# Attention over a graph on one core: all eight key blocks of a tile turned by VectorE and moved in two halves

## The chip, the core and the metric

One core of a Trainium2 chip runs the kernel. The metric is device time in microseconds, the median of the runs shown; lower is better.

## The reference, cut to what matters

4096 nodes with 256 features. Queries come from `masked_x`, keys and values from `x`; `adj` is a 4096 x 4096 mask. Beside the local scores, every node has one score for a global node (`gQ @ gK.T`) and one for itself (`es`), each with a value row of its own.

```python
local_scores = lQ @ lK.T * scale
local_scores = jnp.where(adj_matrix, local_scores, jnp.float32(-1000000000.0))
max_score = jnp.maximum(jnp.max(local_scores, axis=1, keepdims=True), jnp.maximum(global_scores, es))
le = jnp.exp(local_scores - max_score)
ge = jnp.exp(global_scores - max_score)
ee = jnp.exp(es - max_score)
denom = jnp.sum(le, axis=-1, keepdims=True) + ge + ee
res = le / denom @ lV + ge / denom * gV + ee / denom * eV
x_recon = jnp.maximum(res, masked_x)
```

The output is the layer norm of `x + x_recon`.

## The kernel before, in words

**Tiles and slots.** A first stage (to about 67 us) makes keys and values for all nodes and keeps them in SBUF, each number as a high and a low part. Then 32 tiles of 128 query nodes run, in pairs: `par` is the place in a pair, t = 2 i + par. A tile has eight blocks of 512 keys, and every engine's list is written out by hand in eight slots j = 0 to 7 for one tile, in which work of several tiles stands side by side. Each engine runs its own list in order, and semaphores tie the lists together. The first pair and the last two are straight code, the others a loop.

**TensorE** (`slot`, line 395 on). In slot j: the scores of block j of tile t (`scores`: three passes by two feature chunks, six matmuls of 512 columns, lines 393 to 395); in slots 3 and 4 four transposes of a 128 x 128 square (`transpose_weights`, line 528), for blocks 0 and 1 of the tile before; then the values of one block (`weigh_values`: four times one matmul of 512 and one of 256 columns, lines 541 and 543), four slots behind the scores, so that slot 4 has block 0 of the tile before. Slot 4 also has the own-node product (`self_values`, six matmuls of 258 columns); slot 2 of every second tile transposes `masked_x` of the next pair. Scores wait until VectorE has masked the block two before (there are two PSUM banks for them); values wait for the low half of their block, `pt_ready`.

**VectorE.** For a block: `mask_scores` (line 802) adds the bias to the scores and takes their maximum; `weights_lo` (841) makes the low half `pt_lo` of the turned probabilities. For a tile: `row_max` (810), the three turns of `turn_squares` (834: two blocks each, all 32 x 32 squares transposed), `split_masked_x` (684, 686), the own-node term (`add_self_bias`, 818, which copies it out of PSUM to `ev`), and `finish`: the sum of the exponentials and its reciprocal, the values with the global and the own-node term (852 to 862), reconstruction and addition of x (867, 870), moments (873, 876), y (880). `finish` of tile t stands in slots 4 to 7 of tile t + 2.

**ScalarE.** `exps` (630) in four pieces of two blocks, in the order 1, 2, 3, 0; `keep` (639) copies the four squares on the diagonal; `weights_hi` (649) makes the high half `pt_hi`, three slots behind.

**SyncE** issues every transfer from one queue. `move` (291): after all three turns, twelve transfers inside SBUF put the other squares of blocks 2 to 7 where their transposes belong (32 partitions by two runs of 384 numbers each). Then the reload of `adj_in` for the tile after next, of `m_in` in every second tile, of `fin_in` (309, 310; waits until the tile before has added x), and the store of y.

**GpSimd** makes the bias from `adj_in` in four pieces (352), each as soon as its part of `score` is free again, and the inverse deviation (360, 363).

## Time and profile before

| | |
|---|---|
| median of 3 runs | 859.45 us (858.65 to 859.89) |
| profiled execution, its span | 857.9 us |
| outside its span, against the median | 1.55 us |
| TensorE busy, matmuls | 841.6 us, 98% of the span |
| VectorE busy | 644.8 us, 75% |
| ScalarE busy | 432.5 us, 50% |
| GpSimd busy | 169.2 us, 20% |
| transfers inside SBUF by `move` | 372 of 96 KB each |
| mean clock granted to TensorE | 0.997 of full speed |

Busy time of TensorE is modelled to the end of each matmul, and matmuls overlap: the start of one to the start of the next is what a matmul costs in a stream. The same holds, less strongly, for VectorE and ScalarE, whose short steps begin before the one ahead has quite ended. An interval from start to start is therefore used wherever two steps follow each other.

### The profile page before, as it was taken

Reading aid. Unit: us, or ns where it says so; the run is one execution under the profiler, and the core shown is the slowest. Engines: PE = TensorE matmul, PEld = TensorE weight load, DVE = VectorE, ACT = ScalarE, POOL = GpSimd, SP = SyncE. Lnnn points to the kernel's source line nnn. Section 1 sums busy time; section 2 is a strip of 40 time slices with the busy share of each in tenths; the row PEclk is TensorE's granted clock in tenths of the full one; section 3 lists DMA queues with packets and bytes.
Section 4 is the critical chain, followed back from the end, with each engine's and each line's share of the span. In section 5 each row is a group of like instructions: output and inputs, shape, how many; then the busy total and the mean of one; then the engine's idle time right before and its main releaser. Section 6 shows DMA issues by size and latency. Waiting matters only on the chain.

```text
span 857.9 us, 14934 instructions
## 1 busy us (share of the span) xinstructions
PE 841.6 (98%) x4512; PEld 716.9 (84%) x4512; DVE 644.8 (75%) x1359; ACT 432.5 (50%) x717; POOL 169.2 (20%) x200
## 2 busy tenths in 40 slices
PE   7999899999999999999999999999999999999996
PEld 5997788888888888888888888888888888888885
DVE  4777677777887777777887777777877777778765
ACT  2542545555554445555554445555544455555542
POOL 0004021222211221221212221221212211222200
PEclk9999999999999999999999999999999999999998
DMA  7211343332323343332323333432324343432220
GB/s 215 75 47 62 93 105 99 98 98 72 92 76 96 98 104 98 98 97 66 91 77 102 98 104 89 107 84 74 92 76 109 98 104 86 110 76 76 58 56 25
DMA packets 59391, 76.77 MB, mean 89 GB/s; under 512 B 8816, under 2 KB 55280, under 8 KB 59376
## 3 DMA queue, kind: packets, MB, share of 16 engines
q1 hardware_dynamic: 59376, 76.58, 33.8%
q8 instruction: 8, 0.13, 0.1%
q14 instruction: 7, 0.06, 0.0%
HBM read 35.78 MB, written 4.19 MB: 47 GB/s over the span
## 4 chain that ended last, share of the span: by engine, by line
PE 95%; DMA 1%; SPq 1%; DVE 1%; ACT 0%; issue 0%; POOLq 0%; POOL 0%; DVEq 0%
PE ps L541 27%; PE ps L395 16%; PE ps L393 16%; PE ps L394 16%; PE ps L543 14%; PE ps L528 3%; DMA x_in<-in_x_dram 1%; SPq L291 1%; PE ps L429 1%; PE ps L411 1%; DVE turned L834 0%; ACT score L630 0%; DMA score<-turned 0%; DVE pt_lo L841 0%; ACT pt_hi L649 0%
## 5 line engine op out<-in xcount | busy, mean ns | idle before, releaser
L541 PE MATMUL ps<-val,pt_hi 128*128 128x512 f32 x1024 | 377.2, 401 | 1.1 <-DVE pt_lo L841 1.1
L543 PE MATMUL ps<-val,pt_lo 128*128 128x256 f32 x1024 | 287.3, 281 | 0.0
L802 DVE CUSTOM_DVE_ANT_0 score<-ps,score 128x512 f32<-128x512 f32 x256 | 176.4, 690 | 107.3 <-PE ps L395 98.1
L649 ACT ACTIVATE pt_hi<-score 128x512 fp32r<-128x512 f32 x186 | 116.7, 628 | 249.5 <-PE ps L543 224.2
L541 PEld LDWEIGHTS ps<-val,pt_hi 128*128 128x128 f32 x1024 | 192.7, 188 | 44.2 <-DVE pt_lo L841 2.7
L352 POOL TENSOR_SCALAR score<-adj_in 128x1024 f32<-128x1024 uint8 x128 | 134.5, 1051 | 437.7 <-DVE pt_lo L841 236.6
L393 PE MATMUL ps<-kt_hi,mt_hi 128*128 128x512 f32 x512 | 203.9, 398 | 2.1 <-DVE ev L802 2.1
L395 PE MATMUL ps<-kt_hi,mt_lo 128*128 128x512 f32 x512 | 203.3, 397 | 0.0
L394 PE MATMUL ps<-kt_lo,mt_hi 128*128 128x512 f32 x512 | 201.7, 394 | 0.0
L543 PEld LDWEIGHTS ps<-val,pt_lo 128*128 128x128 f32 x1024 | 192.7, 188 | 7.6
L841 DVE TENSOR_TENSOR pt_lo<-score,pt_hi 128x512 fp32r<-128x512 f32 x186 | 126.8, 682 | 30.0 <-ACT pt_hi L649 29.7
L630 ACT ACTIVATE score<-score,neg_max 128x1024 f32<-128x1024 f32 x128 | 145.4, 1138 | 0.0
L393 PEld LDWEIGHTS ps<-kt_hi,mt_hi 128*128 128x128 f32 x512 | 97.1, 190 | 23.2 <-DVE ev L802 2.3
L395 PEld LDWEIGHTS ps<-kt_hi,mt_lo 128*128 128x128 f32 x512 | 96.2, 188 | 22.6
L834 DVE STREAM_TRANSPOSE turned<-score 128x1024 f32<-128x1024 f32 x93 | 108.3, 1215 | 0.3 <-ACT score L630 0.3
L394 PEld LDWEIGHTS ps<-kt_lo,mt_hi 128*128 128x128 f32 x512 | 96.5, 188 | 12.7
L639 ACT ACTIVATE score<-turned 32x768 f32<-32x768 f32 x124 | 104.1, 840 | 2.5 <-DVE turned L834 0.2
L649 ACT ACTIVATE pt_hi<-ps 128x512 fp32r<-128x512 f32 x70 | 41.9, 599 | 110.1 <-PE ps L528 109.8
L841 DVE TENSOR_TENSOR pt_lo<-ps,pt_hi 128x512 fp32r<-128x512 f32 x70 | 48.4, 691 | 23.3 <-ACT pt_hi L649 23.3
L360 POOL TENSOR_SCALAR var_eps<-mean_var 128x1 f32<-128x1 f32 x32 | 6.6, 206 | 245.0 <-DVE mean_var L876 245.0
L528 PEld LDWEIGHTS ps<-ident,score 128*128 128x128 f32 x280 | 34.7, 140 | 8.6
L528 PE MATMUL ps<-ident,score 128*128 128x128 f32 x280 | 41.9, 272 | 0.0
(88 smaller groups left out, 618.9 us busy)
## 6 DMA issues: line engine op xcount, KB each, us to landing
score<-turned SPq DMA_DIRECT2D x372, 96.0 KB, 2.2
adj_in<-in_adj_dram SPq DMA_DIRECT2D x32, 512.0 KB, 3.4
m_in<-in_L_gnn_masked_x_dram SPq DMA_DIRECT2D x16, 256.0 KB, 3.5
x_in<-in_x_dram SPq DMA_DIRECT2D x8, 512.0 KB, 4.1
fin_in<-in_L_gnn_masked_x_dram SPq DMA_DIRECT2D x32, 128.0 KB, 2.1
fin_in<-in_x_dram SPq DMA_DIRECT2D x32, 128.0 KB, 2.1
out_dram<-y SPq DMA_DIRECT2D x32, 128.0 KB, 1.7
raw_wlq<-in_L_gnn_Wlq_dram SPq DMA_DIRECT2D x1, 256.0 KB, 2.9
```

The lines of the kernel that those rows point to most:

```text
L352: gp.tensor_scalar(score[par][:, cols], adj_in[par][:, cols], -1.0, MASKED, ALU.add, ALU.mult).then_inc(bias_ready, 1)
L393: pe.matmul(o, w_hi, m_hi, start=start, stop=False, skip_group_check=True)
L394: pe.matmul(o, w_hi, m_lo, start=False, stop=False, skip_group_check=True)
L395: return pe.matmul(o, w_lo, m_hi, start=False, stop=stop, skip_group_check=True)
L541: pe.matmul(ps[:, O_BANK + par, :], pt_hi[g % 2][:, w], val[:, chunk, :], start=(chunk == 0), stop=False, skip_group_check=True)
L543: last = pe.matmul(ps[:, O_BANK + par, 0:D], pt_lo[g % 2][:, w], val[:, chunk, 0:D], start=False, stop=(chunk == N // P - 1), skip_group_c ...
L630: act.activation(score[par][:, cols], score[par][:, cols], ACT.Exp, bias=neg_max[par][:], accum_out=parts[par][:, piece:piece + 1]).then_i ...
L639: act.activation(squares(par)[rows, :, a], turned[rows, a], ACT.Copy).then_inc(kept, 1)
L649: act.activation(by_squares(pt_hi[g % 2][:]), transposed(par, g, g < stayed(i, par)), ACT.Copy).then_inc(pt_hi_ready, 1)
L802: dve.tensor_tensor_reduce(mine, ps[:, S_BANK + j % 2, :], mine, 1.0, LOWEST, ALU.add, ALU.max, ev[par][:, D + 2 + j:D + 3 + j]).then_inc( ...
L834: dve.transpose(squares_out.rearrange("p b k q -> p k b q"), score[par][:, piece_keys(piece)].rearrange("p (k b q) -> p k b q", b=QUADS, q ...
L841: dve.tensor_tensor(by_squares(pt_lo[g % 2][:]), transposed(par, g, g < stayed(i, par)), by_squares(pt_hi[g % 2][:].bitcast(F32)), ALU.sub ...
```

## The change

All four pieces (eight blocks) of a tile are turned by VectorE, one in each of slots 0 to 3, ahead of that slot's mask. The exponentials run in the order 0, 1, 2, 3. The moves go out in two halves, each of twelve transfers over two pieces (32 partitions by two runs of 256 numbers), with a semaphore for each half; SyncE's list has the first half, half a reload of `adj_in`, the reload of `fin_in` (which waits for the addition of x of three tiles back, now in slot 4), the second half, and the rest. TensorE transposes only tile 31, all eight blocks, into the banks of the scores. Splits trail the scores by five slots, values by six. The own-node product moves to slot 6 and alternates between two PSUM banks, where it stays until `own_part` reads it; VectorE copies out two columns only (`top_of_others`). GpSimd scales the global value row and the own-node bias and adds them (`shared_part`, three steps). Moments and y of a tile move a tile later, to slots 4 and 5; the value sums stand in slot 6, the reconstruction in slot 7. There is one `adj_in`, loaded in halves. The one-off global key moves one slot back, and the second pair is straight code too.

```diff
-MOVED = 6
-STAYED = BLOCKS - MOVED
-MOVED_KEYS = MOVED * KEYS
-MOVED_PIECES = PIECES - EDGES.index(STAYED)
-PIECE_ORDER = ((1, 2, 3), (0,))
 HALVES = 2
-HALF = MOVED // HALVES
+HALF = PIECES // HALVES
+RUN = N // PIECES // QUADS
 MOVES = 16 * QUADS * (QUADS - 1)
+SPLIT_LAG = 5
+VALUE_LAG = 6
 SCALE = D ** -0.5
 MASKED = 1.0e9
 LOWEST = -3.0e38
 EPS = 1.0e-5
 
 
-S_BANK, T_BANK, O_BANK, M_BANK, E_BANK = 0, 2, 4, 6, 7
+S_BANK, T_BANK, O_BANK, M_BANK = 0, 0, 4, 6
+E_BANK = (3, 7)
...
+def behind(i, par, j, lag):
+
+    return back(i, par, 1 if j >= lag else 2) + ((j - lag) % BLOCKS,)
...
-        turned = sb("turned", [P, QUADS, HALVES, HALF * SUB, B], F32)
+        turned = sb("turned", [P, PIECES, QUADS, RUN], F32)
...
+            return score[par][:].rearrange("p (s a r) -> p s a r", s=PIECES, a=QUADS)
...
+            def load_adj(t, h):
+                cols = slice(h * N // HALVES, (h + 1) * N // HALVES)
+                sp.dma_start(adj_in[:, cols], adj_tiles[t][:, cols]).then_inc(adj_loaded[h], 16)
+
+            for h in range(HALVES):
+                load_adj(0, h)
...
+            def move(i, par, h):
+
+                sp.wait_ge(turned_ready, PIECES * (2 * i + par) + HALF * (h + 1))
                 for shift in range(1, QUADS):
                     for a in range(QUADS):
                         b = (a + shift) % QUADS
-                        sp.dma_start(squares(par)[b * B:(b + 1) * B, :, a],
-                                     turned[a * B:(a + 1) * B, b]).then_inc(moved[par], 16)
+                        sp.dma_start(squares(par)[b * B:(b + 1) * B, half(h), a],
+                                     turned[a * B:(a + 1) * B, half(h), b]).then_inc(moved[par][h], 16)
+
+            def next_adj(i, par, h):
+                t = 2 * i + par
+                if exists(i) and (par == 0 or exists(i + 1)):
+                    sp.wait_ge(bias_ready, PIECES * t + HALF * (h + 1))
+                    keep_apart(sp)
+                    load_adj(t + 1, h)
...
+                pi, ppar = back(i, par, 1)
+                fi, fpar = back(i, par, 2)
+                oi, opar = back(i, par, 3)
+                if exists(pi) and not is_last(pi, ppar):
+                    move(pi, ppar, 0)
+                next_adj(i, par, 0)
+                if exists(fi):
+                    if isinstance(i, int) and t == 2:
                         sp.wait_ge(prep_dve, PREP_DVE)
-                    at_least(sp, fin_used, t - 1)
-                    sp.dma_start(fin_in[:, 0, :], m_tiles[t - 1]).then_inc(fin_loaded, 16)
-                    sp.dma_start(fin_in[:, 1, :], x_tiles[t - 1]).then_inc(fin_loaded, 16)
-                if exists(i - 1):
-                    sp.wait_ge(y_ready, t - 1)
-                    sp.dma_start(out_tiles[t - 2], y[:]).then_inc(out_stored, 16)
-
-            for i in range(1):
+                    at_least(sp, fin_used, t - 2)
+                    sp.dma_start(fin_in[:, 0, :], m_tiles[t - 2]).then_inc(fin_loaded, 16)
+                    sp.dma_start(fin_in[:, 1, :], x_tiles[t - 2]).then_inc(fin_loaded, 16)
+                if exists(pi) and not is_last(pi, ppar):
+                    move(pi, ppar, 1)
+                next_adj(i, par, 1)
+                if par == 0 and exists(i) and exists(i + 1):
+                    sp.wait_ge(mt_ready, i + 1)
+                    sp.dma_start(m_in[:], m_pairs[i + 1]).then_inc(m_loaded, 16)
+                if exists(oi):
+                    sp.wait_ge(y_ready, t - 2)
+                    sp.dma_start(out_tiles[t - 3], y[:]).then_inc(out_stored, 16)
...
+                    gp.wait_ge(adj_loaded[piece // HALF], 16 * (t + 1))
...
+                    gp.wait_ge(pt_ready, BLOCKS * (t - 2) + EDGES[piece + 1])
...
+            def shared_part(i, par):
+
+                t = 2 * i + par
+                gp.wait_ge(ge_ready, t + 1)
+                at_least(gp, own_ready, t)
+                keep_apart(gp)
+                gp.tensor_scalar(by_gv[:], gv[:], parts[par][:, PIECES:PIECES + 1], None,
+                                 ALU.mult).then_inc(gv_scaled, 1)
+                gp.tensor_scalar(by_bev[:], bev_all[:], parts[par][:, PIECES + 1:PIECES + 2], None,
+                                 ALU.mult).then_inc(bev_scaled, 1)
+                gp.wait_ge(gv_scaled, t + 1)
+                gp.wait_ge(bev_scaled, t + 1)
+                keep_apart(gp)
+                gp.tensor_tensor(by_gv[:], by_gv[:], by_bev[:], ALU.add).then_inc(shared_ready, 1)
...
+                pi, ppar = back(i, par, 1)
+                fi, fpar = back(i, par, 3)
+                if exists(i):
+                    bias(i, par, 1)
+                    bias(i, par, 2)
+                if exists(pi):
+                    shared_part(pi, ppar)
+                if exists(i):
+                    bias(i, par, 3)
                 if exists(fi):
                     inverse_deviation(fi, fpar)
                 if exists(ni):
-                    for piece in range(PIECES - MOVED_PIECES, PIECES):
-                        bias(ni, npar, piece)
-
-            for piece in range(PIECES):
-                bias(0, 0, piece)
-            tile(0, 0)
-            tile(0, 1)
-            with gp.Fori(1, PAIRS - 1) as i:
+                    bias(ni, npar, 0)
...
@@ -558,15 +577,15 @@
             def slot(i, par, j):
                 if exists(i):
                     scores(i, par, j)
-                ti, tpar = back(i, par, 1 if j >= 3 else 2)
-                if exists(ti) and (j - 3) % BLOCKS < stayed(ti, tpar):
-                    transpose_weights(ti, tpar, (j - 3) % BLOCKS)
-                vi, vpar = back(i, par, 1 if j >= 4 else 2)
+                ti, tpar, g = behind(i, par, j, SPLIT_LAG)
+                if exists(ti) and is_last(ti, tpar):
+                    transpose_weights(ti, tpar, g)
+                vi, vpar, g = behind(i, par, j, VALUE_LAG)
                 if exists(vi):
-                    weigh_values(vi, vpar, (j - 4) % BLOCKS)
+                    weigh_values(vi, vpar, g)
                 if isinstance(i, int) and i == 0 and par == 0:
                     global_key(j)
-                if j == 4 and exists(i):
+                if j == 6 and exists(i):
                     self_values(i, par)
                 if par == 1 and j == 2 and exists(i) and exists(i + 1):
...
                     rows = slice(a * B, (a + 1) * B)
-                    act.activation(squares(par)[rows, :, a], turned[rows, a], ACT.Copy).then_inc(kept, 1)
+                    act.activation(squares(par)[rows, half(h), a], turned[rows, half(h), a],
+                                   ACT.Copy).then_inc(kept, 1)
 
...
+                gi, gpar, g = behind(i, par, j, SPLIT_LAG)
+                if exists(pi) and j == 0:
+                    exps(pi, ppar, 0)
+                if exists(gi):
+                    weights_hi(gi, gpar, g)
+                if exists(pi) and j < PIECES - 1:
+                    exps(pi, ppar, j + 1)
+                if exists(pi) and not is_last(pi, ppar) and j in (2, 4):
+                    keep(pi, ppar, (j - 2) // 2)
...
+            def top_of_others(i, par):
 
                 t = 2 * i + par
                 dve.wait_ge(e_ready, t + 1)
...
+                at_least(dve, ge_ready, t - 1)
+                dve.tensor_copy(tops[par][:, 0:2], ps[:, E_BANK[par], D:D + 2]).then_inc(e_copied, 1)
+
+            def own_part(i, par):
+
+                t = 2 * i + par
+                dve.wait_ge(shared_ready, t + 1)
+                dve.scalar_tensor_tensor(own[:], ps[:, E_BANK[par], 0:D], parts[par][:, PIECES + 1:PIECES + 2],
+                                         by_gv[:], ALU.mult, ALU.add).then_inc(own_ready, 1)
+
+            def turn_squares(i, par, piece):
...
+                t = 2 * i + par
+                dve.wait_ge(exp_ready, PIECES * t + piece + 1)
+                h, within = divmod(piece, HALF)
+                if within == 0:
+                    at_least(dve, kept, QUADS * (HALVES * (t - 1) + h + 1))
...
+            def add_values(i, par):
...
+                dve.wait_ge(pv_done, BLOCKS * (t + 1))
+                dve.wait_ge(own_ready, t + 1)
+                dve.tensor_tensor(acc[:], o[:, 0:D], own[:], ALU.add).then_inc(o_added, 1)
+                dve.wait_ge(o_added, t + 1)
+                dve.tensor_tensor(acc[:], o[:, D:2 * D], acc[:], ALU.add).then_inc(o_used, 1)
...
+                if exists(pi) and not is_last(pi, ppar) and j < PIECES:
+                    turn_squares(pi, ppar, j)
+                if j == BLOCKS - 1:
+                    if exists(gi):
+                        weights_lo(gi, gpar, g)
+                    if exists(i):
+                        top_of_others(i, par)
+                        mask_scores(i, par, j)
                         row_max(i, par)
-                if exists(ti) and not comes_first:
-                    weights_lo(ti, tpar, (j - 3) % BLOCKS)
-                if j == 6 and exists(i):
-                    add_self_bias(i, par)
-                fi, fpar = back(i, par, 2)
-                if exists(fi):
-                    finish(fi, fpar, j)
+                else:
+                    if exists(i):
+                        mask_scores(i, par, j)
+                    if exists(gi):
+                        weights_lo(gi, gpar, g)
+                if j == 4 and exists(ni):
+                    moments(ni, npar)
+                if j == 5:
+                    if exists(i) and par == 1 and exists(i + 1):
+                        split_masked_x(i + 1, 0)
+                    if exists(i) and par == 0 and not (isinstance(i, int) and i == 0):
+                        split_masked_x(i, 1)
+                    if exists(ni):
+                        normalise(ni, npar)
+                if j == 6 and exists(ai):
+                    add_values(ai, apar)
+                if j == 7:
+                    if exists(ai):
+                        reconstruct(ai, apar)
+                    if exists(pi):
+                        own_part(pi, ppar)
```

## Rows read from the trace of the kernel before

**Rows 1.** The page's first line: the span.

```profile
span 857.9 us, 14934 instructions
```

**Rows 2.** The page's chain that ended last, shares by line.

```profile
PE ps L541 27%; PE ps L395 16%; PE ps L393 16%; PE ps L394 16%; PE ps L543 14%; PE ps L528 3%; DMA x_in<-in_x_dram 1%; SPq L291 1%; PE ps L429 1%; PE ps L411 1%; DVE turned L834 0%; ACT score L630 0%; DMA score<-turned 0%; DVE pt_lo L841 0%; ACT pt_hi L649 0%
```

**Rows 3.** Stages: two tiles; busy us (instructions) by engine, clock, DMA share, GB/s.

```profile
390.54:438.96 48.42, 48.42 (x258) 41.16 (x257) 37.58 (x83) 25.51 (x42) 10.53 (x12) 1.00 0.35 92
```

**Rows 4.** TensorE's timeline over three slots: start us, us, engine, line, operation.

```profile
399.34 0.39 PE L393 MATMUL ps<-kt_hi,mt_hi 128*128 128x512 f32 x1
...
402.14 0.39 PE L393 MATMUL ps<-kt_hi,mt_hi 128*128 128x512 f32 x1
...
405.38 0.39 PE L393 MATMUL ps<-kt_hi,mt_hi 128*128 128x512 f32 x1
...
408.63 0.28 PE L393 MATMUL ps<-we_hi,mt_hi 128*128 128x258 f32 x1
...
409.36 0.41 PE L393 MATMUL ps<-kt_hi,mt_hi 128*128 128x512 f32 x1
```

**Rows 5.** VectorE's timeline, the same tile; in brackets idle time before, and its releaser.

```profile
396.17 3.49 DVE L834 STREAM_TRANSPOSE turned<-score 128x1024 f32<-128x1024 f32 x3
...
400.15 0.68 DVE L802 CUSTOM_DVE_ANT_0 score<-ps,score 128x512 f32<-128x512 f32 x1
...
401.36 0.69 DVE L802 CUSTOM_DVE_ANT_0 score<-ps,score 128x512 f32<-128x512 f32 x1
...
408.74 0.15 DVE L852 TENSOR_REDUCE den<-parts 128x1 f32<-128x6 f32 x1
...
409.88 0.68 DVE L841 TENSOR_TENSOR pt_lo<-score,pt_hi 128x512 fp32r<-128x512 f32 x1
...
411.07 0.69 DVE L802 CUSTOM_DVE_ANT_0 score<-ps,score 128x512 f32<-128x512 f32 x1 [0.51 <-PE ps L395]
...
416.65 0.69 DVE L802 CUSTOM_DVE_ANT_0 score<-ps,score 128x512 f32<-128x512 f32 x1
...
417.39 0.16 DVE L810 TENSOR_REDUCE neg_max<-ev 128x1 f32<-128x10 f32 x1
```

**Rows 6.** First tiles, timelines of VectorE, SyncE's queue and TensorE, by start.

```profile
81.39 0.16 DVE L810 TENSOR_REDUCE neg_max<-ev 128x1 f32<-128x10 f32 x1
...
83.05 3.51 DVE L834 STREAM_TRANSPOSE turned<-score 128x1024 f32<-128x1024 f32 x3 [0.27 <-ACT score L630]
...
86.59 9.03 SPq L291 DMA_DIRECT2D score<-turned  x12
...
87.21 0.50 PE L393 MATMUL ps<-kt_hi,mt_hi 128*128 128x512 f32 x1 [2.05 <-DVE ev L802]
...
97.88 0.69 DVE L841 TENSOR_TENSOR pt_lo<-score,pt_hi 128x512 fp32r<-128x512 f32 x1 [5.28 <-ACT pt_hi L649]
...
98.63 0.49 PE L541 MATMUL ps<-val,pt_hi 128*128 128x512 f32 x1 [0.59 <-DVE pt_lo L841]
...
100.14 0.39 PE L393 MATMUL ps<-kt_hi,mt_hi 128*128 128x512 f32 x1
```

**Rows 7.** SyncE's queue in a steady tile: one group of twelve moves.

```profile
399.68 7.68 SPq L291 DMA_DIRECT2D score<-turned  x12
```

**Rows 8.** Line 880: instructions; duration ns least/median/most, first and last start.

```profile
L880 DVE TENSOR_SCALAR y<-acc,mean_var,rstd x32: 403/696/990, 126.7 to 855.3; 128x256 f32<-128x256 f32 x32
```

**Rows 9.** The end, timelines of ScalarE and VectorE.

```profile
831.55 0.61 ACT L649 ACTIVATE pt_hi<-score 128x512 fp32r<-128x512 f32 x1
...
833.20 0.62 ACT L649 ACTIVATE pt_hi<-score 128x512 fp32r<-128x512 f32 x1
...
851.14 0.48 DVE L856 SCALAR_TENSOR_TENSOR acc<-gv,parts,ps 128x256 f32<-128x256 f32 x1 [1.50 <-PE ps L543]
...
853.16 0.42 DVE L870 TENSOR_TENSOR acc<-acc,fin_in 128x256 f32<-128x256 f32 x1
...
855.35 0.41 DVE L880 TENSOR_SCALAR y<-acc,mean_var,rstd 128x256 f32<-128x256 f32 x1 [1.02 <-POOL rstd L363]
```

More of the change, by code:

```diff
@@ L201, in gnn_resnorm @@
         turned_ready = sem("turned_ready")
-        moved = [sem(f"moved{k}") for k in range(2)]
+        moved = [[sem(f"moved{k}_{h}") for h in range(HALVES)] for k in range(2)]
         kept = sem("kept")
@@ L579, in _ @@
             pair(0)
-            with pe.Fori(1, PAIRS - 1) as i:
+            pair(1)
+            with pe.Fori(2, PAIRS - 1) as i:
                 pair(i)
@@ L668, in _ @@
             pair(0)
-            with act.Fori(1, PAIRS - 1) as i:
+            pair(1)
+            with act.Fori(2, PAIRS - 1) as i:
                 pair(i)
@@ L916, in _ @@
             pair(0)
-            with dve.Fori(1, PAIRS - 1) as i:
+            pair(1)
+            with dve.Fori(2, PAIRS - 1) as i:
                 pair(i)
@@ L920, in _ @@
             pair(PAIRS)
+            for j in range(BLOCKS):
+                slot(PAIRS + 1, 0, j)
 DVE_WT = 2
```

255 lines of the change are left out of this document (95 added, 160 removed).

## Prediction, made before the changed kernel was run

> **What bounds the kernel now.** I read four views: the chain that ended last, the stages, then the timelines of TensorE and VectorE over one tile. The profiled execution's span is 857.9 us [rows 1]; the median of the three runs shown is 859.45, so 1.55 us lie around the span, and I add them back at the end. The chain [rows 2] is TensorE almost alone: scores (lines 393 to 395), values (541, 543), and 3% for line 528, the transposes that the change takes away. Over two tiles TensorE is busy for all of 48.42 us [rows 3], 24.21 a tile, while VectorE is busy for 37.58. So in the steady part nothing is worth anything unless it shortens TensorE's own list.
>
> **What the list costs.** A tile is eight slots. In the TensorE timeline [rows 4] a slot without transposes goes from 399.34 to 402.14, 2.80 us, one with four transposes from 402.14 to 405.38, 3.24. The four transposes cost **0.44 us** although each is far longer by itself: they overlap. The own-node product costs 409.36 - 408.63 = 0.73. Scores and values of a slot have 3072 columns each, so 1.40 us each.
>
> The Trainium skill, "TensorE: Matmul & The Clock Gate", Part 4, puts a transpose at about 275 ns in a kernel. Eight of these a tile in series would be 2.2 us a tile, and by that the change would bring about 68 us; the two timeline rows show 0.88 a tile, and the measurement decides.
>
> **Transposes removed.** Tiles 0 to 30 lose two groups of four each; tile 31 keeps its eight groups. Tiles 1 to 30: 60 x 0.44 = **26.4 us off**. Tile 0's two groups lie in the fill, below. A tile becomes 24.21 - 0.88 = 23.33.
>
> **Does something else become late?** I count in us from a tile's first scores: slot j begins at 2.80 j, slot 7 at 20.33 (own-node product in slot 6), the next tile at 23.13 (0.4 more every second tile, for the transposes of masked_x, which only adds room). Four places:
>
> (a) *The tile boundary.* The first turn of a tile now stands ahead of the first mask on VectorE, and values of block 3, in the next tile's slot 1, wait for all of it. From the start of scores 7: to its mask 1.71 (409.36 to 411.07 [rows 4, 5]); to the row maximum 0.74 (416.65 to 417.39 [rows 5]); to the first turn, exponential between, 1.66 (81.39 to 83.05 [rows 6]); turn 1.16 (a third of 3.49 [rows 5]); mask and low half 1.21 together (400.15 to 401.36); and 0.15 until TensorE starts (97.88 to 98.63 [rows 6], less 0.60, about half of the 1.21). Sum 6.63. TensorE needs it after five half slots, 7.00. **Margin 0.37.** VectorE's two 256-column steps after the row maximum fit inside the 1.66, while it waits for the exponential.
>
> (b) *The end of a tile.* From scores 6, after the same 1.71, VectorE does mask and low half 1.21, the value sums 1.14 (408.74 to 409.88, apart from one step that becomes cheaper), low half 0.60 and a two-column copy, not above 0.16 (the duration of neg_max): 4.82. Mask 7 can start 3.53 + 1.71 = 5.24 after scores 6. **Margin 0.42.** All rows of this are [rows 5]. In sum VectorE gains a fourth turn and trades 256-column steps about one for one: 18.8 + 1.2 = 20.0 us in 23.33.
>
> (c) *The moves.* The second turn ends near 4.8; twelve issues take 7.68 [rows 7], to 12.5, and 2.26 later VectorE can work on the result (95.62 to 97.88, the end of the issues at 86.59 to the low half [rows 6]): 14.8, against a need of 18.2 - 0.75 = 17.4. The packet count of a transfer stays (32 rows by two pieces), so I keep the issue time. Then SyncE waits to reload fin_in for an addition that moved to slot 4, about 14.6; the second twelve wait behind that and two loads (about 1 us: at most twice a move's 0.64), go out from 15.6 to 23.3, and are usable at 25.6, that is 2.4 into the next tile. Values of block 4 are due there at 7.0 - 0.75 = 6.3; ScalarE has block 4's split in its queue ahead of the third exponential, but reaches it only near 3. Cover left: 2 us or more. SyncE's tile is 24 x 0.64 and about 3 for six other issues, 18.4 of 23.33.
>
> (d) *Copies and GpSimd.* ScalarE copies eight pieces of 512 columns, not four of 768; ScalarE is busy 25.51 of 48.42 [rows 3], and 3 us more fit. GpSimd is busy 10.53 of 48.42; three new steps at the 0.88 of that row's mean (10.53 / 12, bias steps of four times their columns among them; below, nothing) change no due time, as their reader is at the tile's end. I take no cost for either.
>
> A rule speaks against (b). VectorE's y step takes 403 ns at best and 696 in the middle [rows 8]: something shares a path with it. The Trainium skill, "SBUF — State Buffer", section "SBUF: two separate sides", says that VectorE and GpSimd share a port pair which one holds for a whole instruction, also when VectorE reads two SBUF operands, as all eight low halves of a tile now do. The y rows agree in kind. By the rows a collision costs 0.29 us, less than either margin; two in one place would pass them, and that is in rival A.
>
> **The fill.** Values now trail scores by six slots, not four. Before, slot 7 of tile 1 begins at 100.14 [rows 6] with three blocks of values done. After: I put tile 0's row maximum 0.4 later than 81.39, because the one-off global key moves one slot back (bounds 0 and 1). First turn 83.45, ends 84.6; mask to 85.2; second turn to 86.4; twelve issues, at the 9.03 which this first round took [rows 6] (7.68 by [rows 7]), to 95.5; 2.26 and 0.75 later, at 98.5, the first values start; with 1.40 and 0.73, slot 7 begins at 100.65 with one block done. Cost 0.5 + 2 x 1.40 = **3.3 us** (2.0 at the short issue time, 4.0 at worst).
>
> **The tail.** After the last scores, four splits each stand behind an exponential: 1.65 us a round (831.55 to 833.20 [rows 9]) against 1.40 of values, 0.25 each for three, and about 1.2 for the first (its path: 1.71 + 0.74 + 1.66 + 0.61 for the split + 0.75 = 5.47 against three half slots, 4.20, less a hand-over). Before, two such rounds already cost about 0.5. That is 1.95 - 0.5 = 1.45. At the very end, moments and y of tile 30 now stand on VectorE between the last low half and tile 31's sums. VectorE was free at 851.14 - 1.50 = 849.64, and the sums' small steps before that took about 0.34. From there (849.3) the addition to y takes 2.19 (853.16 to 855.35), y 0.41, the small steps 0.3: first sum at 852.2 against 851.14 (all [rows 9]); one step of 0.48 less follows: 0.5. Tail **2.0 us** (0 to 3).
>
> **Sum.** 857.9 - 26.4 + 3.3 + 2.0 = 836.8; with 1.55, **838.3 us**; with the fill's and the tail's ends, 835 to 840.
>
> **Rivals.**
> A. *A thin margin is overrun*: the new order is tight at (a) and (b), 0.4 us of 23; two port collisions or one slower exponential cost 0.2 to 0.5 on 30 tiles, 6 to 15 us: 844 to 853, about 848. For it: both margins are small. Against: every term is a measured interval, and the same steps repeat to 0.01 us.
> B. *Slower than before: the turn ahead of the mask holds the scores.* Before, in tile 1, TensorE stood still for 2.05 us (before 87.21 [rows 6]) because masks waited behind three turns. If the boundary path (a) grows by 1.1 us a tile (0.37 of margin and 21.1 / 30 = 0.7), the gain is gone; if it grows by that stall's 2.05, 30 x 1.68 = 50 us are lost on the forecast: about 888. Against: there TensorE had no values to work on, and the turns now come one by one.
> C. *The moves become the bound*: more than 0.85 us an issue instead of 0.64 puts the second half past its cover and fills SyncE's tile (24 x 0.85 + 3 = 23.4); the fill's 9.03 for twelve, 0.75 each, stays under it. At 0.9 a tile would be 24.6: 30 x 1.3 = 39 us over the forecast, 877.
> D. *The transposes were free*: excluded unless their 3% of the chain [rows 2] is not real; 859.
>
> **How the numbers follow.** Forecast, 834 to 842: 0.66. A: 0.17. B: 0.05. C: 0.05. D: 0.02. Better than 834 (a fill without the long issue, a cheaper tail): 0.05. The range 833 to 851 holds the forecast and most of A and of the better end, about 0.85. This kernel's measurement tells 0.2%, 1.7 us, from no change. Faster: 0.66 + 0.17 + 0.05 = 0.88, and 0.01 of C; same: D and 0.01 of C, 0.03; slower: B and the rest of C, 0.08.
>
> **What would show it.** Right: slots of 2.80 throughout, a tile of 23.3, no wait of TensorE for line 841's low halves between 110 and 800. (a) is wrong if values of block 3 wait for VectorE in every tile; (b) if mask 7 starts later than 1.71 after scores 7; (c) if ScalarE's block 0 or 4 waits for a move while TensorE waits too. Fill: slot 7 of tile 1 near 100.7. A tile well above 23.4 would make the prediction wrong.

## The result, and the profile after

The changed kernel takes **838.89 us** (838.11 to 840.11, 4 runs) against 859.07 (858.65 to 859.89) for the kernel before on the same chip: a ratio of 0.9762, 95% interval 0.9748 to 0.9776. The forecast was 838.3, range 833 to 851. The page of the profiled execution: span, busy time by engine, chain by line.

```profile
span 837.3 us, 15336 instructions
...
PE 817.3 (98%) x4264; PEld 693.3 (83%) x4264; DVE 654.6 (78%) x1389; ACT 489.0 (58%) x841; POOL 248.9 (30%) x295
...
PE ps L560 28%; PE ps L416 17%; PE ps L414 17%; PE ps L415 16%; PE ps L562 14%; PE ps L450 1%; SPq L288 1%; PE ps L432 1%; DMA x_in<-in_x_dram 1%; PE ps L547 0%; PE ps L481 0%; DVE pt_lo L868 0%; ACT score L650 0%; DMA score<-turned 0%; ACT pt_hi L671 0%
```

The span fell by 20.6 us from [rows 1]. The chain is still TensorE; the transposes, 3% in [rows 2], are now line 547 with 0%. Stages of the same profile (columns as in [rows 3]): two steady tiles, and the moment of the first values.

```profile
382.16:429.30 47.14, 47.14 (x244) 39.91 (x243) 38.63 (x86) 29.18 (x50) 15.47 (x18) 1.00 0.44 112
97.40:101.40 4.00, 4.00 (x16) 3.58 (x17) 2.67 (x7) 0.63 (x1) 1.05 (x1) 0.58 0.40 89
```

TensorE never waits in the steady part. In the second stretch its granted clock is 0.58, mostly the 1.2 GHz level; more on that below. TensorE's timeline after the change, at the fill, at a tile boundary and at the end (scores are line 414, values 560, own-node product the rows with we_hi), and then the one row of the kernel before that the comparison needs, the last tile's slot 7.

```profile
97.37 0.51 PE L560 MATMUL ps<-val,pt_hi 128*128 128x512 f32 x1 [3.68 <-DVE pt_lo L868]
...
99.61 0.42 PE L414 MATMUL ps<-we_hi,mt_hi 128*128 128x258 f32 x1
...
100.89 0.63 PE L414 MATMUL ps<-kt_hi,mt_hi 128*128 128x512 f32 x1
...
404.47 0.41 PE L414 MATMUL ps<-kt_hi,mt_hi 128*128 128x512 f32 x1
...
411.46 0.39 PE L560 MATMUL ps<-val,pt_hi 128*128 128x512 f32 x1
...
801.19 0.41 PE L414 MATMUL ps<-kt_hi,mt_hi 128*128 128x512 f32 x1
...
806.78 0.50 PE L560 MATMUL ps<-val,pt_hi 128*128 128x512 f32 x1 [1.22 <-DVE pt_lo L868]
```

```profile
826.70 0.39 PE L393 MATMUL ps<-kt_hi,mt_hi 128*128 128x512 f32 x1
```

These rows cut the span in three. Slot 7 of tile 1 begins at 100.89, before at 100.14 [rows 6]: +0.75. From there to slot 7 of tile 31 it is 801.19 - 100.89 = 700.30, before 826.70 - 100.14 = 726.56: **-26.26** in 30 tiles. From there to the end it is 36.11, before 31.20: +4.91, of which two blocks of values that now lie behind the last scores are 2.80 and the rest is 2.11. Sum -20.6, the whole change of the span.

VectorE's timeline after, in the same places (mask line 825, row maximum 833, turn 861, low half 868, two-column copy 841, moments from 899, y 911, sums from 877).

```profile
81.83 0.16 DVE L833 TENSOR_REDUCE small<-tops 128x1 f32<-128x10 f32 x1
83.49 1.25 DVE L861 STREAM_TRANSPOSE turned<-score 128x1024 f32<-128x1024 f32 x1 [1.50 <-ACT score L650]
...
405.11 0.68 DVE L868 TENSOR_TENSOR pt_lo<-score,pt_hi 128x512 fp32r<-128x512 f32 x1
405.71 0.15 DVE L841 COPY tops<-ps 128x2 f32<-128x2 f32 x1
406.18 0.69 DVE L825 CUSTOM_DVE_ANT_0 score<-ps,score 128x512 f32<-128x512 f32 x1 [0.32 <-PE ps L416]
...
406.91 0.16 DVE L833 TENSOR_REDUCE small<-tops 128x1 f32<-128x10 f32 x1
...
408.84 1.25 DVE L861 STREAM_TRANSPOSE turned<-score 128x1024 f32<-128x1024 f32 x1 [0.78 <-ACT score L650]
410.00 0.65 DVE L825 CUSTOM_DVE_ANT_0 score<-ps,score 128x512 f32<-128x512 f32 x1
...
410.59 0.69 DVE L868 TENSOR_TENSOR pt_lo<-score,pt_hi 128x512 fp32r<-128x512 f32 x1
...
429.28 0.15 DVE L841 COPY tops<-ps 128x2 f32<-128x2 f32 x1
...
452.41 0.15 DVE L841 COPY tops<-ps 128x2 f32<-128x2 f32 x1
...
827.32 0.69 DVE L868 TENSOR_TENSOR pt_lo<-ps,pt_hi 128x512 fp32r<-128x512 f32 x1 [1.16 <-ACT pt_hi L671]
827.93 0.41 DVE L899 TENSOR_TENSOR acc<-acc,fin_in 128x256 f32<-128x256 f32 x1
...
830.44 0.15 DVE L877 TENSOR_REDUCE small<-parts 128x1 f32<-128x6 f32 x1
```

The copies of line 841 give the tile: 23.57 and 23.13 in turn (the longer one has the transposes of masked_x), 23.35 on average, before 24.21 [rows 3]. This pair of numbers is the measure in the experiments: the stretch before the first tile differs by up to 3 us between executions of kernels that are alike there (tile 0's row maximum at 80.8 to 83.8), and the tile doesn't. Two more answers of this trace: SyncE's queue (moves line 288, reloads of fin_in 310 and 311), and line 911, the y step, columns as in [rows 8].

```profile
86.51 7.98 SPq L288 DMA_DIRECT2D score<-turned  x12
...
412.46 7.64 SPq L288 DMA_DIRECT2D score<-turned  x12
...
422.51 0.34 SPq L310 DMA_DIRECT2D fin_in<-in_L_gnn_masked_x_dram  x1
...
423.38 7.72 SPq L288 DMA_DIRECT2D score<-turned  x12
```

```profile
L911 DVE TENSOR_SCALAR y<-acc,small x32: 403/404/414, 145.2 to 834.7; 128x256 f32<-128x256 f32 x32
```

### The profile page after: what moved, and what is told of

It is laid out like the page before. It is cut to its first block, busy times and chain, and to the rows that moved or that the text cites. A ratio compares the mean times of both kernels' runs of the same rounds, so it can differ in the third digit from the quotient of the medians.

```text
span 837.3 us, 15336 instructions
## 1 busy us (share of the span) xinstructions
PE 817.3 (98%) x4264; PEld 693.3 (83%) x4264; DVE 654.6 (78%) x1389; ACT 489.0 (58%) x841; POOL 248.9 (30%) x295
## 4 chain that ended last, share of the span: by engine, by line
PE 95%; DVE 2%; SPq 1%; DMA 1%; issue 1%; ACT 1%; POOL 0%; POOLq 0%; DVEq 0%
PE ps L560 28%; PE ps L416 17%; PE ps L414 17%; PE ps L415 16%; PE ps L562 14%; PE ps L450 1%; SPq L288 1%; PE ps L432 1%; DMA x_in<-in_x_dram 1%; PE ps L547 0%; PE ps L481 0%; DVE pt_lo L868 0%; ACT score L650 0%; DMA score<-turned 0%; ACT pt_hi L671 0%
## 5 line engine op out<-in xcount | busy, mean ns | idle before, releaser
L671 ACT ACTIVATE pt_hi<-score 128x512 fp32r<-128x512 f32 x248 | 156.4, 631 | 187.7 <-PE ps L562 181.6
L868 DVE TENSOR_TENSOR pt_lo<-score,pt_hi 128x512 fp32r<-128x512 f32 x248 | 171.7, 692 | 9.4 <-ACT pt_hi L671 9.4
L861 DVE STREAM_TRANSPOSE turned<-score 128x1024 f32<-128x1024 f32 x124 | 153.8, 1241 | 24.2 <-ACT score L650 24.2
L659 ACT ACTIVATE score<-turned 32x512 f32<-32x512 f32 x248 | 155.2, 626 | 5.2 <-DVE turned L861 0.7
L650 ACT ACTIVATE score<-score,small 128x1024 f32<-128x1024 f32 x128 | 145.4, 1136 | 0.0
L647 ACT ACTIVATE parts<-tops,small 128x2 f32<-128x2 f32 x32 | 9.5, 296 | 96.8 <-DVE small L833 96.8
L365 POOL TENSOR_SCALAR by_bev<-bev_all,parts 128x256 f32<-128x256 f32 x32 | 36.5, 1141 | 0.0
L363 POOL TENSOR_SCALAR by_gv<-gv,parts 128x256 f32<-128x256 f32 x32 | 29.8, 931 | 17.3 <-DVE own L847 7.5
L370 POOL TENSOR_TENSOR by_gv<-by_gv,by_bev 128x256 f32<-128x256 f32 x32 | 23.5, 733 | 4.4
L650 ACT ACTIVATION_READ_ACCUMULATOR score<-score,small 128x1 f32 x128 | 23.6, 185 | 0.0
```

The costliest lines, as they stand in the source:

```text
L650: act.activation(score[par][:, cols], score[par][:, cols], ACT.Exp, bias=neg_max[par][:], accum_out=parts[par][:, piece:piece + 1]).then_i ...
L659: act.activation(squares(par)[rows, half(h), a], turned[rows, half(h), a], ACT.Copy).then_inc(kept, 1)
L671: act.activation(by_squares(pt_hi[g % 2][:]), transposed(par, g, is_last(i, par)), ACT.Copy).then_inc(pt_hi_ready, 1)
L861: dve.transpose(turned[:, piece].rearrange("p b (k q) -> p k b q", q=B), score[par][:, piece_keys(piece)].rearrange("p (k b q) -> p k b q" ...
L868: dve.tensor_tensor(by_squares(pt_lo[g % 2][:]), transposed(par, g, is_last(i, par)), by_squares(pt_hi[g % 2][:].bitcast(F32)), ALU.subtra ...
```

## Experiments

All start from the changed kernel. Ratios are to the kernel before on the same chip; "tile" is the pair of distances between two-column copies.

**1. The transposes' work put back.**

```diff
+                pi, ppar = back(i, par, 1)
+                if j in (3, 4) and exists(pi) and not is_last(pi, ppar):
+                    for k in range(SUB):
+                        pe.transpose(ps[:, 2, k * P:(k + 1) * P], ident[:], ident[:])
```

> The changed kernel with the work of the removed transposes put back on TensorE alone: in slots 3 and 4 of the 31 tiles that are moved, four transposes of the identity into a bank that nobody reads; VectorE's turns, the moves and every order stay. Theory (TensorE's own list is the bound, and the change gains what it takes off that list): 31 x 2 x 0.44 = 27.3 us back on, about 866 us, a ratio to the kernel before of about 1.008, and slots with the four transposes 3.24 us long. Rival (the gain came from the new order of the masks and turns and from the later values, and the transposes filled time in which TensorE would have waited): under 8 us back on, 839 to 847 us, a ratio of 0.976 to 0.986.

Measured: 867.31 us, ratio 1.0076 (1.0058 to 1.0093), span 865.5; tile 24.46 and 24.02, +0.89 each. TensorE's timeline over a slot with four transposes:

```profile
404.76 0.39 PE L414 MATMUL ps<-kt_hi,mt_hi 128*128 128x512 f32 x1
...
406.16 0.60 PE L586 MATMUL ps<-ident 128*128 128x128 f32 x4
...
408.01 0.39 PE L414 MATMUL ps<-kt_hi,mt_hi 128*128 128x512 f32 x1
```

The slot is 3.25 where one without them is 2.80 (401.96 to 404.76). Of the 0.45, 0.35 lie between the first transpose and the values (406.16 to 406.51), and the rest behind them: the first product of values is followed 0.32 later and not 0.23. What these eight small instructions cost, 0.89 a tile, is all of the 0.86 by which the tile had become shorter: the new order, the turns, the moves and the lags bring nothing by themselves, they only make room to leave the transposes out. The rival falls.

**2. How much room the boundary path has.** One fill behind the first turn, then, in a second kernel, four (range(4)):

```diff
+                if j == 0 and exists(pi) and not is_last(pi, ppar):
+                    for k in range(1):
+                        dve.memset(ps[:, 2, k * P:(k + 1) * P], 0.0)
```

> The changed kernel with one small fill on VectorE (128 columns of an idle PSUM bank set to zero) right behind the first turn and ahead of the first mask of each moved tile, so that the boundary path grows by the fill's duration, which the trace will show (0.13 to 0.25 us as an estimate, between the 59 ns of a one-column fill and the 226 ns of a 128-column step). Theory (the boundary path has the margin of 0.37 us that the prediction worked out): no change, 838 to 840 us, ratio 0.974 to 0.978. Rival (the margin in the trace after the change is only about 0.1 us, from the end of the low half at 411.34 to the start of the values at 411.46): the fill less 0.12 in each of 30 tiles, 0 to 4 us, 839 to 843 us, ratio 0.976 to 0.981.

> The same with four such fills in a row, in four separate pieces of the bank: 0.5 to 1.0 us on the boundary path. Theory (margin 0.37): four fills less 0.37, times 30 tiles: 4 to 19 us, 843 to 858 us. Rival (margin 0.12): 11 to 26 us, 850 to 865 us. A third (values can wait, TensorE takes it up elsewhere): under 2 us, 839 to 841 us. The difference between this and the run with one fill, set against the difference of the fills' durations in the two traces, gives the margin: a slope of 30 us for each us of fill once the margin is used.

Measured: one fill 843.26 us, ratio 0.9799 (0.9783 to 0.9816), tile 23.74 and 23.24; four fills 855.66, ratio 0.9944 (0.9928 to 0.9961), tile 24.05 and 23.77. The step from turn to mask grew from 1.17 to 1.34 and to 1.77, so the fills are 0.17 and 0.60 long. VectorE, then TensorE, at one boundary with four fills:

```profile
415.34 0.17 DVE L833 TENSOR_REDUCE small<-tops 128x1 f32<-128x10 f32 x1
...
417.27 1.25 DVE L861 STREAM_TRANSPOSE turned<-score 128x1024 f32<-128x1024 f32 x1 [0.78 <-ACT score L650]
418.54 0.59 DVE L925 MEMSET ps<- 128x128 f32 x4
419.03 0.67 DVE L825 CUSTOM_DVE_ANT_0 score<-ps,score 128x512 f32<-128x512 f32 x1
```

```profile
419.66 0.40 PE L416 MATMUL ps<-kt_hi,mt_lo 128*128 128x512 f32 x1
420.38 0.50 PE L560 MATMUL ps<-val,pt_hi 128*128 128x512 f32 x1 [0.32 <-DVE pt_lo L868]
420.71 0.28 PE L562 MATMUL ps<-val,pt_lo 128*128 128x256 f32 x1
```

Values start 0.72 after the last scores product and not 0.23: 0.49 late here, 0.43 in every other tile. So the margin is 0.60 - 0.49 = **0.11** and 0.60 - 0.43 = **0.17**, not 0.37. And the first product behind the wait is followed 0.33 later, not 0.23: each stall costs 0.10 on top, here called the restart. 0.49 + 0.10 and 0.43 + 0.10, on average 0.56, is the growth of the tile. One fill of 0.17 just uses the margin up: its cost of 0.14 a tile is almost all restart. With one fill the time lies 3.3 above the theory's range and 0.3 above the rival's: neither had a term for the restart. With four fills it lies in both ranges, which were wide because the fills' length was open; at the measured 0.60 a margin of 0.37 would have given about 7 us (an estimate: 0.23 in each of 30 tiles) and not 17. So the margin of 0.37 falls.

**3. Where the missing margin is.** The row maximum to the first turn is 1.93 above. It is 1.66 in the tiles that are written out ahead of the loop (81.83 to 83.49) and behind it, and 1.87 and 1.93 in turn in the loop. In both engines the wait that decides stood ahead of others, long met. The other order was tried in the kernel with four fills:

```diff
-                    act.wait_ge(max_ready, t + 1)
                     at_least(act, den_ready, t - 1)
+                    act.wait_ge(max_ready, t + 1)
...
-                dve.wait_ge(exp_ready, PIECES * t + piece + 1)
                 h, within = divmod(piece, HALF)
...
+                dve.wait_ge(exp_ready, PIECES * t + piece + 1)
                 dve.transpose(turned[:, piece].rearrange("p b (k q) -> p k b q", q=B),
```

> The kernel with four fills behind the first turn, in which, besides, the waits in front of the turn and of the first exponential are put in another order: those that have long been met come first, and the wait for the row maximum (ScalarE) and for the exponential (VectorE) comes last. In the trace of the changed kernel the first turn begins 1.66 us after the row maximum in tiles that are written out, and 1.87 to 1.93 in those of the loop. Theory (in the loop, the waits that follow the deciding one take time of their own, and this makes up the prediction's missing margin): 1.93 falls to 1.66 or less, each tile loses 0.2 to 0.3 us of the 0.56 that four fills cost, and the time falls from 855.7 to 846 to 850 us. Rival (the loop's tiles are later for another reason, such as slower engines or memory traffic): 855 to 856.5 us, and 1.87 to 1.93 stay.

Measured: 850.72 us, ratio 0.9889 (0.9874 to 0.9904), tile 23.89 and 23.56, 0.19 less on average than with four fills alone. VectorE at one boundary:

```profile
412.44 0.16 DVE L833 TENSOR_REDUCE small<-tops 128x1 f32<-128x10 f32 x1
...
414.20 1.25 DVE L861 STREAM_TRANSPOSE turned<-score 128x1024 f32<-128x1024 f32 x1 [0.62 <-ACT score L650]
```

1.76 here and 1.66 in the tile after. The waits' order is worth 0.17 to 0.21 a tile, so the theory stands for the loop, though the time is 0.7 us above its range. The starts of the first exponential tell the two engines apart: the exponential came 0.08 earlier behind the row maximum in one tile of two (0.48 to 0.40) and the same in the other, and the turn came 0.09 and 0.21 earlier behind the exponential; so most of it is VectorE's wait. One observation speaks against a simple story: in written-out tiles other than the first, the same order made 1.66 into 1.76 to 1.82. Why was not tried.

**4. The end of a tile.** A fill of 512 columns ahead of the copy and the last mask:

```diff
                     if exists(i):
+                        dve.memset(ps[:, 2, :], 0.0)
                         top_of_others(i, par)
```

> The changed kernel with one fill of 512 columns of an idle PSUM bank on VectorE ahead of the two-column copy and the last mask of each tile, so that the end of a tile gets some 0.6 us more (estimate: four times the 0.15 that one fill of 128 columns added, 0.60 for four of them). Theory 1 (the prediction's margins: 0.42 us at the end of the tile, then 0.37 on the boundary path): 0.18 is left over at the mask and is taken up by the boundary, no change, 838 to 840 us. Theory 2 (the margins as the runs with fills show them: VectorE stands idle for 0.32 ahead of the last mask, and the boundary path has only some 0.03 left): 0.60 - 0.32 - 0.03 = 0.25 a tile, 30 tiles: 7.5 us, about 846 us.

Measured: 840.03 us, ratio 0.9762 (0.9747 to 0.9777), tile 23.66 and 23.17. VectorE:

```profile
405.51 0.68 DVE L868 TENSOR_TENSOR pt_lo<-score,pt_hi 128x512 fp32r<-128x512 f32 x1
...
406.30 0.48 DVE L927 MEMSET ps<- 128x512 f32 x1
406.69 0.15 DVE L841 COPY tops<-ps 128x2 f32<-128x2 f32 x1
406.70 0.68 DVE L825 CUSTOM_DVE_ANT_0 score<-ps,score 128x512 f32<-128x512 f32 x1
```

Low half to copy is 1.18, before the fill 0.60 (405.11 to 405.71): 0.58 more. Low half to mask is 1.19 against 1.07: 0.12 more. So 0.46 was room, close to the 0.42 worked out; the 0.12 that is left over meets the 0.11 of the boundary, and one tile in two shows a restart. By the time (0.03 above its upper end) it is theory 1 and not theory 2's 846; by the tile (+0.065) something between the two.

**5. The two halves of the move undone** (one group of twelve transfers behind the fourth turn):

```diff
-                sp.wait_ge(turned_ready, PIECES * (2 * i + par) + HALF * (h + 1))
+                sp.wait_ge(turned_ready, PIECES * (2 * i + par + 1))
...
-                        sp.dma_start(squares(par)[b * B:(b + 1) * B, half(h), a],
-                                     turned[a * B:(a + 1) * B, half(h), b]).then_inc(moved[par][h], 16)
+                        sp.dma_start(squares(par)[b * B:(b + 1) * B, :, a],
+                                     turned[a * B:(a + 1) * B, :, b]).then_inc(moved[par][0], 16)
```

> The changed kernel with the two halves of the move undone: after all four turns one group of twelve transfers, each of the whole width (128 pieces to a transfer where a half has 64), and every waiting split waits for that group. The fourth turn ends about 11 us into a tile. Theory (the halves are what let block 0 arrive in time; an issue takes what it took in halves, 0.64 us): issues from 11 to 18.7, usable at 21 against a need of 17.4: 3.6 us short, and TensorE stands still ahead of block 0 in each of 30 tiles for some 2.5 to 4 us: 75 to 120 us, 915 to 960 us. Rival 1 (an issue takes time by its pieces, so 1.28 us each: twelve take 15.4, usable at 29): 11 us short, above 1100 us. Rival 2 (moves are hidden whatever their form): 839 to 842 us.

Measured: 963.62 us, ratio 1.1203 (1.1174 to 1.1233). SyncE's queue, a stall on TensorE, and the stages behind three stalls (of 2.20, 2.71 and 2.20 us):

```profile
420.76 7.72 SPq L288 DMA_DIRECT2D score<-turned  x12
```

```profile
404.50 0.79 PE L558 MATMUL ps<-val,pt_hi 128*128 128x512 f32 x1 [2.71 <-DVE pt_lo L866]
```

```profile
376.92:380.42 3.50, 3.50 (x13) 3.12 (x14) 3.31 (x10) 0.53 (x1) 1.04 (x1) 0.53 0.32 108
404.50:408.00 3.50, 3.50 (x14) 3.11 (x15) 3.23 (x10) 0.55 (x1) 1.04 (x1) 0.57 0.62 211
431.89:435.40 3.51, 3.51 (x20) 3.12 (x21) 3.40 (x11) 0.63 (x1) 1.05 (x1) 1.00 0.35 115
```

A transfer of twice the pieces takes SyncE the same 0.64 (7.72 / 12): rival 1 falls, and rival 2 with it. TensorE waits 2.2 to 2.7 in each tile, at the lower end of the theory's 2.5 to 4 or below it, yet tiles are 26.0 to 27.9 long, about 4 more than 23.35. The rest is mostly the clock, for which the theory had no term: 0.53 and 0.57 behind the first two of these stalls, 1.00 behind the third. From the end of one stall to the end of the next it is 27.6 us behind the first (376.92 to 404.50) and 26.1 behind the third (431.89 to 458.01). The 125 us over the changed kernel lie just above the theory's 120.

**6. The lag of the values.**

```diff
-SPLIT_LAG = 5
-VALUE_LAG = 6
+SPLIT_LAG = 4
+VALUE_LAG = 5
```

> The changed kernel with splits four slots behind the scores in place of five and values five in place of six. Theory (the sixth slot is needed: in the trace of the changed kernel the first half's transfers are issued until 5.2 us before the values use them, land 2.0 later, and split and low half follow, so that one slot earlier, 2.80, block 0 comes about 1 us late in each of 30 tiles): 24 to 36 us more, less 1.4 in the fill: 862 to 874 us. Rival (the longer lag was not needed, the wait at the start of each half is covered): 837.5 us, 1.4 better than the changed kernel by the fill alone.

Measured: 874.5 us, ratio 1.0169 (1.0153 to 1.0184), tile 24.4. ScalarE now waits for a move ahead of block 0 and of block 4, 60 times in all. The sixth slot is needed; 0.5 us above the theory's range.

**7. The slow clock in the fill.**

```diff
+                if isinstance(i, int) and (i, par, j) == (0, 1, 6):
+                    for k in range(14):
+                        pe.matmul(ps[:, 2, :], kt_hi[:, 0, 0:P], kt_hi[:, 0, 0:KEYS], start=True, stop=True,
+                                  skip_group_check=True)
```

> The changed kernel with 14 products of 512 columns into an idle bank ahead of the first values (slot 6 of tile 1), where TensorE stood idle for 3.68 us. In the trace of the changed kernel the granted clock is 0.58 from 97.4 to 101.4, after that idle time, and a block of values takes 2.24 us there where it takes 1.40 later. Theory (the clock fell because TensorE stood still): the clock stays at 1.00, the block of values and the own-node product take 1.40 and 0.73, and 1.2 to 1.8 us go: about 837.3 us. Rival (the slow stretch has another cause, for example the transfers that land in it): no change, 838 to 839.5 us, and the stretch stays slow.

Measured: 837.92 us, ratio 0.9746 (0.9732 to 0.9759), span 836.1. Stage and TensorE's timeline:

```profile
97.40:101.40 4.00, 3.65 (x20) 3.20 (x21) 3.53 (x8) 0.73 (x2) 1.05 (x1) 1.00 0.49 112
```

```profile
97.75 0.50 PE L560 MATMUL ps<-val,pt_hi 128*128 128x512 f32 x1 [1.01 <-DVE pt_lo L872]
...
100.00 0.41 PE L414 MATMUL ps<-kt_hi,mt_hi 128*128 128x512 f32 x1
```

First values to slot 7 is 2.25, without the products 3.52 (97.37 to 100.89); the copies of tiles 1 and 2 are 22.93 apart and not 24.29. So standing still was the cause, and 1.3 us come back at this place. The interval of the ratio overlaps that of the changed kernel, so the time alone doesn't show it.

**8. The tail, and the best version.** Four kernels on one chip: the changed kernel again; moments and y of tile 30 moved ahead of the last low halves, with block 3 split ahead of the first exponential of the drain's first tile (`first`; the drain is what runs behind the last scores); this with experiment 7; and this with experiment 3's order of waits, without fills.

```diff
-                if j == 4 and exists(ni):
+                drain = isinstance(i, int) and (i, par) == (PAIRS, 1)
+                if j == (0 if drain else 4) and exists(ni):
                     moments(ni, npar)
+                if drain and j == 1:
+                    normalise(ni, npar)
...
-                if exists(pi) and j == 0:
+                if exists(pi) and j == 0 and not first:
                     exps(pi, ppar, 0)
                 if exists(gi):
                     weights_hi(gi, gpar, g)
+                if exists(pi) and j == 0 and first:
+                    exps(pi, ppar, 0)
```

> The changed kernel once more, beside the three that follow on the same chip: a ratio of 0.976 to the kernel before, 0.9748 to 0.9776.

> The changed kernel with two steps of its tail moved: in the drain the moments and the y step of tile 30 come in slots 0 and 1, ahead of the last low halves, and not behind the last one; and in the first drained tile ScalarE splits block 3 ahead of the first exponential. Theory (both lie on the path that sets the end, as the prediction's tail says: VectorE spends 827.93 to 830.44 on tile 30 ahead of the sums of tile 31, and TensorE waits 1.22 at 806.78 for the first low half): 2.0 to 3.3 us less, 835.6 to 837 us. Rival (the sums of tile 31 wait for the last values anyhow, the split for ScalarE): under 0.5 us, 838.4 to 839.5 us.

> The moved tail and the dummy products in the fill together: they lie at opposite ends of the span, so their gains add: 1.2 and 2.0 to 3.3 us, 834 to 836 us, a ratio to the kernel before of about 0.971.

> The same with the waits ahead of the first exponential and of the turns in the other order, without fills. Theory (the boundary path had 0.03 us of margin before this and is no bound, TensorE's list is): the same time as without it within 1 us, though the first turn begins 0.2 us earlier in the loop. Rival (the boundary costs something in each tile after all): 0.1 us a tile, 3 us less.

| | time, us | ratio (95%) | span | A | B | C |
|---|---|---|---|---|---|---|
| changed, again | 838.81 | 0.9741 (0.9717 to 0.9765) | 837.4 | 4.01 | 700.69 | 36.08 |
| tail | 837.73 | 0.9735 (0.9712 to 0.9757) | 836.2 | 3.06 | 700.85 | 35.46 |
| tail, products | 837.71 | 0.9730 (0.9710 to 0.9751) | 836.5 | 2.24 | 700.15 | 35.43 |
| tail, products, order | 837.15 | 0.9729 (0.9708 to 0.9749) | 834.8 | 2.23 | 699.95 | 35.50 |

A is from the first values to slot 7 of tile 1, B from there to slot 7 of tile 31, C the rest, by starts in TensorE's timeline. The intervals overlap, so by the times none is faster than the changed kernel. The repeat's ratio lies 0.0007 below its forecast interval. The moved tail gives 1.1 by the medians, less than its theory (2.0) and more than its rival (0.5), both together miss their 834 to 836, and the order's theory (the same within 1 us) holds. In the traces the products give 0.8 to 1.8 in A and 0.5 to 0.7 in B (without them the slow clock reaches past slot 7: it is 0.50 from 100.63 to 102.02 in the repeat), the moved tail 0.6 in C, the order 0.2 in B. Something of it is taken back ahead of A: the first twelve issues take 8.5 to 9.0 us in the three kernels with products and 7.8 to 8.1 in the ten runs of kernels without. In each of the three, one issue of the twelve takes 1.03 to 1.58 us (at 93.84, 93.58 and 92.25; the others about 0.6), and beside it the queue that the profile calls instruction moves 16 KB. In the ten others that transfer starts at 97.5 or later, behind the twelve. Why it comes earlier with products was not tried. VectorE at the end of the tail kernel:

```profile
827.19 0.69 DVE L871 TENSOR_TENSOR pt_lo<-ps,pt_hi 128x512 fp32r<-128x512 f32 x1 [1.16 <-ACT pt_hi L671]
827.79 0.15 DVE L880 TENSOR_REDUCE small<-parts 128x1 f32<-128x6 f32 x1
...
829.64 0.42 DVE L885 TENSOR_TENSOR acc<-ps,own 128x256 f32<-128x256 f32 x1 [1.50 <-PE ps L562]
```

The sums now wait for the last values, which the rival named: instead of the 2.51 that VectorE spent on tile 30, 0.96 was on the path (last values to the end 6.88, before 7.84). The earlier split lost 0.3 (slot 7 to the last values 28.58, before 28.27); that it pushes the next exponentials back is the likely reason. With the waits' order changed the tile stays 23.57 and 23.13: the boundary path is no bound in the changed kernel.

## Why the prediction was right, and where its steps were not

**The bound and the list.** Thirty tiles were to lose 26.4 us and lost 26.26; the tile was to be 23.33 and is 23.35. Experiment 1 shows that it is TensorE's list, at 0.44 for four transposes. The price of the Trainium skill ("TensorE: Matmul & The Clock Gate", "Part 4: PE-mode transpose", about 275 ns each) would have put 2.2 us a tile back, if paid one after the other. The trace does not agree: 0.89 came, 0.11 for each.

**(a) The tile boundary: the step that missed.** "To the first turn, exponential between, 1.66" was taken from the first tile, which is written out; in the loop it is 1.87 to 1.93. All other terms held: scores 7 to mask 406.18 - 404.47 = 1.71, mask to row maximum 0.73, turn 1.16, and 0.75 from low half to values where these waited (experiment 2). The margin was 0.37 on paper; less 0.21 and 0.27 that is 0.16 and 0.10, and the runs with fills give 0.17 and 0.11. The forecast survived because what was left was still above zero, and that was luck: 0.17 us more, one fill, cost 0.14 a tile, 4.4 us by the medians and 3.2 by the ratios. Rival A didn't come about, but it was nearer than the prediction had it; of B's stall (scores that wait for masks) there is none in the steady part, and D falls with experiment 1.

**(b) The end of a tile** held: 0.46 measured for 0.42. The rule of the Trainium skill on a shared port ("SBUF — State Buffer", section "SBUF: two separate sides") spoke against it. The trace agrees with the rule in kind: the y step, 403 to 990 ns in [rows 8], is 404 at the median where it now stands, and 17 of the 248 low halves take longer than their usual 686 ns, each of them beside a step of GpSimd. Thirteen of these lie in the middle of a tile (0.77 us), three at the end of a tile, on (b) itself (0.75, at 124.75, 148.33 and 778.57), and one behind the last scores (0.90 at 805.82, ahead of TensorE's wait of 1.22); none fell on (a). In size the collisions were smaller than the 0.29 that the prediction read from the y rows: 0.06 to 0.08, and 0.22 once.

**(c) The moves** held within a microsecond. Counted from the tile's first scores at 407.27, the first half's issues end at 12.8 (12.5 predicted), the second group goes out from 16.1 (15.6) and ends at 23.8 (23.3). In the steady part no split waits for a move. Rival C is excluded by 0.64 an issue in halves and whole. That the halves and the lag are needed, experiments 5 and 6 show.

**(d) ScalarE and GpSimd** cost nothing, as TensorE's 47.14 of 47.14 shows; GpSimd went from 10.53 of 48.42 [rows 3] to 15.47 of 47.14, 2.5 us more a tile, close to three steps at the 0.88 of the estimate.

**The fill**: +0.75 + 2.80 = 3.55 for 3.3, by two errors that nearly cancel, which is luck. The twelve issues took 7.98 and not the 9.03 of [rows 6], so the values came at 97.37, not 98.5. The 9.03 did not belong to the first round as such: in the kernel before, one of its issues took 1.83 (SyncE's queue from 93.2 to 94.3),

```profile
92.50 1.83 SPq L291 DMA_DIRECT2D score<-turned  x1
```

and beside it the instruction queue moved 16 KB; in the changed kernel that transfer comes at 98.7, behind the twelve. Then TensorE, after 3.68 us of standing still, ran at a clock of 0.58: values and own-node product took 3.52, not 2.13. The prediction had no term for that, though it had the long wait in its own working.

**The tail**: 2.11 for 2.0. From the last scores to the last values it is 1.35 more than before, beside the two blocks (1.45 predicted; the wait at 806.78 is 1.22 of what is spent there now), and from the last values to the end it is 0.76 more (0.5). Sum: -26.26 + 3.55 + 2.11 = -20.6, forecast -21.1.

## What to carry to other kernels

Where one engine is busy without a gap, price a removed instruction by the distance between its neighbours with and without it, not by its duration; what the change moves elsewhere then costs nothing as long as each new path has a margin. Take the terms of such a path from the steady loop, not from written-out first tiles. A margin can be measured: put in a small known wait, and see from which length on the tile grows.

## What the runs showed of the hardware

- A wait in the loop that has long been met still costs time behind the one that decides: the turn came 0.17 to 0.21 us earlier when the deciding wait stood last, most of it on VectorE. Outside the loop the same order made it 0.10 to 0.16 later in all tiles but the first.
- A stall of TensorE costs more than its length: the product after it is followed 0.10 us later, even after 0.07 us of waiting.
- After 3.68 us of standing still the granted clock was 0.58 over the next 4.0. Behind the thirty stalls of experiment 5 it fell to 0.50 in 26 and stayed at 1.00 in four; of two stalls of 2.20 us one was followed by 0.53 and one by 1.00, so the length alone does not decide. The Trainium skill ("TensorE: Matmul & The Clock Gate", "Loop structure matters more than you think") says that a long wait between products lets the clock fall. Most of these rows agree, four don't; products that nobody reads kept it at 1.00 (experiment 7).
- SyncE issues a move on chip in 0.64 us, whether it is 64 or 128 KB. All 74 issues of moves that took over 1.0 us, in the fourteen traces, have a transfer of 16 KB on the instruction queue beside them.
- A low half of VectorE beside a step of GpSimd took 0.75 to 0.77 us for its usual 0.69 in 16 cases and 0.90 in one; beside other steps, or at another offset, it took no longer.
